# The last level of a triangular inverse in two visits over both column groups, and the values copied by ScalarE and scaled by GpSimd

## What was changed

The last level is done in two visits in place of three: first all 16 products beside the diagonal, into one bank, with the two value heads of a block in turns on the two groups of 64 output partitions; then, after the next head's key products, all 16 corner products in the same manner. ScalarE copies the values of each value head out of PSUM in one instruction without scaling; GpSimd multiplies them by nk2 in place, in SBUF, the second head's behind the scaled decays. VectorE's product for r = 1 is gone, and ScalarE's order between the copies and the exponentials is another. The first solve of a head waits for GpSimd's second product (g_vs). The list of semaphores, counts of waits, the lines ahead of the loop and those of the last head are left out below.

```diff
...
@@ -804,7 +804,7 @@
                 pe.wait_ge(fl["a_sk"], 2 * n + 1)
                 pe.wait_ge(fl["v_ck"], 2 * n + 2)
                 if n:
-                    pe.wait_ge(fl["v_vs"], n)
+                    pe.wait_ge(fl["a_vs"], 2 * n)
                 for t in range(NT):
                     dst = tiles(X)[:, t, :] if n else ps[:, 5 + t // 4 * 2, (t % 4) * P:(t % 4 + 1) * P]
                     last = mm(dst, kT[:, n % 2, t, :], kT[:, n % 2, t, :], start=True, stop=True)
@@ -878,9 +878,7 @@
                 if m:
                     pe.wait_ge(fl["v_R"], 6 * h + 2 * (m - 1) + b + 1)
                 else:
-                    pe.wait_ge(fl["a_vs"], h + 1 if h + 1 < NK else NK + 1)
-                    if h + 1 < NK:
-                        pe.wait_ge(fl["v_vs"], h + 1)
+                    pe.wait_ge(fl["g_vs"], 2 * h + 2)
                     pe.wait_ge(fl["a_p3"], 2 * h + 2)
                 for r in range(R):
                     last = mm(ps[:, b, r * D:(r + 1) * D], PT[:, r * NT + 4 * b + m, :], vs[:, r, 4 * b + m, :],
...
@@ -1031,44 +1029,32 @@
                         if u == U - 1:
                             last.then_inc(fl["p_p2"], 1)
 
-            def beside_64(u):
-
-                return mm(ps[64:P, u // 8, u % 8 * 64:(u % 8 + 1) * 64], MT[0:64, u, 64:P], T64c[0:64, u, :],
-                          start=True, stop=True)
-
-            def block_of_128(u):
-
-                return mm(ps[0:64, u // 8, u % 8 * 64:(u % 8 + 1) * 64], U3s[64:P, u, :], PT[64:P, u, 64:P],
-                          start=True, stop=True)
-
-            def first_beside_64(n):
+            def beside_64(n):
 
                 pe.wait_ge(fl["v_tt"], 2 * n + 2)
                 pe.wait_ge(fl["a_p2"], 2 * n + 2)
                 if 0 < n < NK - 1:
                     pe.wait_ge(fl["v_add"], 8 * n - 5)
-                for u in range(8):
-                    last = beside_64(u)
-                last.then_inc(fl["p_u3"], 1)
-
-            def second_beside_64_and_first_of_128(n):
-
-                pe.wait_ge(fl["a_u3"], 2 * n + 1)
+                for i in range(NT):
+                    for r in range(R):
+                        u = r * NT + i
+                        last = mm(ps[(1 - r) * 64:(2 - r) * 64, 0, i * 64:(i + 1) * 64], MT[0:64, u, 64:P], T64c[0:64, u, :],
+                                  start=True, stop=True)
+                        if i == NT - 1:
+                            last.then_inc(fl["p_u3"], 1)
+
+            def blocks_of_128(n):
+
+                pe.wait_ge(fl["a_u3"], 2 * n + 2)
                 if n == 0:
                     pe.wait_ge(fl["v_ss"], 2)
-                for u in range(8):
-                    beside = beside_64(8 + u)
-                    if u == 7:
-                        beside.then_inc(fl["p_u3"], 1)
-                    block = block_of_128(u)
-                block.then_inc(fl["p_p3"], 1)
-
-            def second_of_128(n):
-
-                pe.wait_ge(fl["a_u3"], 2 * n + 2)
-                for u in range(8, U):
-                    last = block_of_128(u)
-                last.then_inc(fl["p_p3"], 1)
+                for i in range(NT):
+                    for r in range(R):
+                        u = r * NT + i
+                        last = mm(ps[r * 64:(r + 1) * 64, 1, i * 64:(i + 1) * 64], U3s[64:P, u, :], PT[64:P, u, 64:P],
+                                  start=True, stop=True)
+                        if i == NT - 1:
+                            last.then_inc(fl["p_p3"], 1)
 
             gate_and_up(0)
             gate_and_up(1)
@@ -1177,12 +1163,11 @@
             for b in range(B):
                 project_gates(0, 0, b)
             turn_values(0, 0)
-            first_beside_64(0)
+            beside_64(0)
             turn_values(0, 1)
             for b in range(B):
                 project_gates(0, 1, b)
             key_squares(1)
-            second_beside_64_and_first_of_128(0)
 
             for h in range(NK):
                 n, f = h + 1, h + 2
@@ -1191,7 +1176,7 @@
                 if middle:
                     key_products(n)
                 if scan:
-                    second_of_128(h)
+                    blocks_of_128(h)
                 if middle:
                     query_products(n)
                 if h == NK - 1:
@@ -1263,9 +1248,8 @@
                     blocks_of_64(n)
                     output_products(h, 4, 7)
                     turn_values(n, 1)
-                    first_beside_64(n)
+                    beside_64(n)
                     output_products(h, 7, NT)
-                    second_beside_64_and_first_of_128(n)
                 elif middle:
                     project_values(n, 0)
                     project_values(n, 1)
...
@@ -1443,24 +1426,12 @@
                 row = cv_slot(2 + r).rearrange("p b s -> p (b s)")
                 fn(row, row, ACT.Silu).then_inc(fl["a_sv"], 1)
 
-            def values(n, a):
-
-                if a == 0:
-                    act.wait_ge(fl["p_vt"], 2 * n + 1)
-                    act.wait_ge(fl["g_nk"], n + 1)
-                    if n:
-                        act.wait_ge(fl["p_o"], 8 * n)
-                for t in range(4 * a, 4 * a + 4):
-                    last = fn(vs[:, 0, t, :], tiles(Y)[:, t, :], ACT.Copy, scale=nk2[:, n % 2, t:t + 1])
-                if a:
-                    last.then_inc(fl["a_vs"], 1)
-
-            def last_values():
-
-                act.wait_ge(fl["p_vt"], 2 * NK)
-                for t in range(NT):
-                    last = fn(vs[:, 1, t, :], tiles(X)[:, t, :], ACT.Copy, scale=nk2[:, (NK - 1) % 2, t:t + 1])
-                last.then_inc(fl["a_vs"], 1)
+            def values(n, r):
+
+                act.wait_ge(fl["p_vt"], 2 * n + r + 1)
+                if n:
+                    act.wait_ge(fl["p_o"], 8 * n)
+                fn(vs[:, r], tiles((Y, X)[r]), ACT.Copy).then_inc(fl["a_vs"], 1)
 
             def first_states(h, b):
                 act.wait_ge(fl["p_w"], 6 * h + b + 1)
@@ -1540,12 +1511,12 @@
 
             def beside_64(n, a):
                 act.wait_ge(fl["p_u3"], 2 * n + a + 1)
-                fn(U3s[64:P, 8 * a:8 * a + 8], ps[64:P, a, :].rearrange("p (u c) -> p u c", u=8),
+                fn(U3s[64:P, 8 * a:8 * a + 8], ps[(1 - a) * 64:(2 - a) * 64, 0, :].rearrange("p (u c) -> p u c", u=8),
                    ACT.Copy).then_inc(fl["a_u3"], 1)
 
             def blocks_of_128(n, a):
                 act.wait_ge(fl["p_p3"], 2 * n + a + 1)
-                fn(PT[0:64, 8 * a:8 * a + 8, 64:P], ps[0:64, a, :].rearrange("p (u c) -> p u c", u=8),
+                fn(PT[0:64, 8 * a:8 * a + 8, 64:P], ps[a * 64:(a + 1) * 64, 1, :].rearrange("p (u c) -> p u c", u=8),
                    ACT.Copy).then_inc(fl["a_p3"], 1)
 
             row_squares(1)
...
@@ -1677,25 +1648,22 @@
                     blocks_of_32(n, 1)
                 if middle:
                     values(n, 0)
-                    if not ahead:
-                        values(n, 1)
                     beside_32(n, 0)
                     beside_32(n, 1)
-                    if ahead:
-                        values(n, 1)
                     blocks_of_64(n, 0)
                     blocks_of_64(n, 1)
                     silu_value(n, 1)
                 if ahead:
                     decays(f, 0)
+                    values(n, 1)
                 if middle:
                     beside_64(n, 0)
+                    beside_64(n, 1)
                 if middle and not ahead:
-                    last_values()
+                    values(n, 1)
                 if ahead:
                     decays(f, 1)
                 if middle:
-                    beside_64(n, 1)
                     blocks_of_128(n, 0)
                     blocks_of_128(n, 1)
 
@@ -2140,14 +2108,6 @@
                     stt(total[:, t, :], yg[:, a, :], pick[:, t, j:j + 1], total[:, t, :], ALU.mult,
                         ALU.add).then_inc(sm["m_used"], 1)
 
-            def second_values(n):
-
-                dve.wait_ge(fl["p_vt"], 2 * n + 2)
-                dve.wait_ge(fl["g_nk"], n + 1)
-                if n:
-                    dve.wait_ge(fl["p_o"], 8 * n)
-                tt(vs[:, 1], tiles(X), nk2[:, n % 2].unsqueeze(2).broadcast_to([P, NT, P]), ALU.mult).then_inc(fl["v_vs"], 1)
-
             def solve_start(n):
                 dve.wait_ge(fl["d_b"], 32 * (n + 1))
                 if n == 0:
...
@@ -2329,7 +2288,6 @@
                     turned_beside(n)
                     add_outputs(h, 2, 4)
                     key_scales(f)
-                    second_values(n)
                     add_outputs(h, 4, 5)
                     add_outputs(h, 5, 7)
                 elif middle:
@@ -2398,6 +2356,12 @@
                     tt(dec[:, r], dec[:, r], gates[:, 2 * f + r, 0, :].unsqueeze(2).broadcast_to([P, NT, P]),
                        ALU.add).then_inc(fl["g_mask"], 1)
 
+            def scaled_values(n, r):
+
+                pool.wait_ge(fl["g_nk"], n + 1)
```

(25 more changed lines are left out.)

## The program it belongs to

```python
q, k, v = silu(conv(xn @ W_qkvz))            # causal convolution of 4 taps
q, k = l2norm(q) * 128 ** -0.5, l2norm(k)
g = cumsum(-exp(A_log) * softplus(a + dt_bias))   # per chunk
M = -tril((k * beta) @ k.T * decay, k=-1)
T = solve_triangular(eye - M, eye, lower=True)
v_new, k_cumdecay = T @ (v * beta), T @ (k * beta * exp(g))
for each chunk:
    attn = tril(q_i @ k_i.T * decay_i)
    vn = v_i - kcd_i @ state
    out = q_i * exp(g_i) @ state + attn @ vn
    state = state * exp(g_last) + (k_i * exp(g_last - g_i)).T @ vn
x = rmsnorm(out * silu(z)) @ W_out
```

## Baseline

| what | value |
|---|---|
| median of 3 runs | 1544.82 us |
| span of the profiled execution | 1542.9 us |
| TensorE (PE) busy | 1508.1 us, 98% |
| TensorE weight loads (PEld) | 1061.0 us, 69% |
| VectorE (DVE) busy | 1089.5 us, 71% |
| ScalarE (ACT) busy | 818.1 us, 53% |
| GpSimd (POOL) busy | 450.5 us, 29% |
| share of TensorE in the chain that ended last | 92% |

### One profiled run, no edit

One profiled execution on the slowest core, in us unless ns is written; L12 is line 12 of the kernel. 1 busy time (PEld: TensorE's weight loads), 2 busy tenths in 40 slices (PEclk: granted clock), 3 DMA queues, 4 the chain that ended last, 5 costly groups with the idle time before them and its releaser, 6 DMA issues.

```text
span 1542.9 us, 29091 instructions
## 1 busy us (share of the span) xinstructions
PE 1508.1 (98%) x10826; PEld 1061.0 (69%) x10826; DVE 1089.5 (71%) x2403; ACT 818.1 (53%) x1744; POOL 450.5 (29%) x295
## 2 busy tenths in 40 slices
PE   6999999999998999899999999999999999999988
PEld 4666666767656775667767767767767767667667
DVE  5364545465366435588888888888888888888875
ACT  3444445344423334675675665665665665665652
POOL 1000000006024003343543542542642642641611
PEclk9999999999999999999999999999999999999999
DMA  4343443223144433414424424334424334334311
GB/s 136 99 150 96 157 126 107 64 62 130 51 131 128 121 115 115 105 54 122 108 60 121 106 64 121 99 71 120 103 67 119 92 79 119 92 79 117 85 33 35
DMA packets 235850, 152.60 MB, mean 99 GB/s; under 512 B 162176, under 2 KB 205184, under 8 KB 235712
## 3 DMA queue, kind: packets, MB, share of 16 engines
q1 hardware_dynamic: 232640, 142.35, 33.7%
q0 software_dynamic: 3072, 8.39, 1.7%
HBM read 102.72 MB, written 43.78 MB: 95 GB/s over the span
## 4 chain that ended last, share of the span: by engine, by line
PE 92%; DVE 3%; issue 2%; POOL 1%; DMA 1%; ACT 1%; SPq 0%; POOLq 0%; DVEq 0%; ACTq 0%
PE ps L982 7%; PE ps L844 7%; PE ps L605 7%; PE ps L865 7%; PE ps L700 4%; PE ps L630 4%; PE ps L1118 4%; PE ps L734 4%; PE ps L919 3%; PE ps L886 3%; PE ps L620 3%; PE ps L772 3%; PE ps L782 3%; PE ps L896 3%; PE ps L1141 3%; PE ps L918 3%
## 5 line engine op out<-in xcount | busy, mean ns | idle before, releaser
L2426 POOL TENSOR_TENSOR qg<-qT,Ebc 128x1024 f32<-128x1024 f32 x32 | 74.7, 2356 | 289.2 <-PE ps L919 270.6
L1992 DVE SCALAR_TENSOR_TENSOR cv<-ps,cw,cv 128x1022 f32<-128x1022 f32 (+2 forms) x96 | 122.7, 1279 | 18.9 <-ACT cv L1407 15.0
L1474 ACT ACTIVATE vs<-ps 128x256 f32<-128x256 f32 x128 | 49.0, 383 | 150.2 <-PE ps L886 146.1
L2003 DVE SCALAR_TENSOR_TENSOR cv<-ps,cw,cv 128x1022 f32<-128x1022 f32 (+2 forms) x96 | 122.6, 1277 | 4.6 <-ACT cv L1439 2.2
L865 PE MATMUL ps<-xnT,gz 128*128 128x512 f32 x256 | 121.1, 597 | 2.7 <-DVE MT L2036 2.1
L982 PE MATMUL ps<-wout,xT 128*128 128x256 f32 x480 | 120.7, 394 | 1.3 <-DVE total L2129 1.3
L605 PE MATMUL ps<-xrT,cv 128*128 128x512 f32 x256 | 117.8, 593 | 1.1 <-ACT xrT L1304 0.8
L844 PE MATMUL ps<-xnT,gv 128*128 128x512 f32 x256 | 117.6, 603 | 0.5
L1367 ACT ACTIVATE we<-ps,bias 128x128 f32<-128x128 f32 (+3 forms) x128 | 65.7, 525 | 98.2 <-DVE bias L1812 98.2
L2129 DVE SCALAR_TENSOR_TENSOR total<-ps,rr,total 128x256 f32<-128x256 f32 x240 | 110.3, 480 | 9.2 <-PE ps L982 4.0
L1808 DVE TENSOR_TENSOR ps<-ps,causal_neg 128x128 f32<-128x128 f32 x128 | 37.4, 292 | 105.2 <-PE ps L630 105.2
(11 more groups left out here) (266 smaller groups left out, 3567.8 us busy)
## 6 DMA issues: line engine op xcount, KB each, us to landing
xs_dram<-zeros SPq DMA_DIRECT2D x16, 1024.0 KB, 7.6
dec<-grow_dram SPq DMA_DIRECT2D x32, 512.0 KB, 4.8
Ebc<-erow_dram SPq DMA_DIRECT2D x32, 512.0 KB, 5.1
cv<-in_wqk SPq DMA_DIRECT2D x16, 512.0 KB, 3.6
keys_dram<-T64c SPq DMA_DIRECT2D x15, 512.0 KB, 3.3
sz<-keys_dram SPq DMA_DIRECT2D x60, 128.0 KB, 3.0
xn<-xs_dram SPq DMA_DIRECT2D x47, 128.0 KB, 2.1
ys_dram<-yg SPq DMA_DIRECT2D x47, 128.0 KB, 2.0
```

Source lines behind the costliest of these rows:

```text
L1992: ins = stt(row, pair(bank)[:, :, 0:S - k], cw[:, f, i, TAPS - 1 - k:TAPS - k], row, ALU.mult, ALU.add)
L2003: ins = stt(row, pair(bank)[:, :, 0:S - k], cw[:, n, 2 + r, TAPS - 1 - k:TAPS - k], row, ALU.mult, ALU.add)
```

## Timing with the edit

The edit cost 1.1% of the run time.

The changed kernel took 1560.91 us (median; 1559.87 to 1562.78) against 1545.99 us in the same runs: a ratio of 1.0111, 95% interval 1.0096 to 1.0126. It is 15 us slower.

What follows compares the result with a forecast made beforehand. TensorE, busy 98% of the span, was taken as the bound. Its 17 us gain turns into a wait for GpSimd; 14 heads times 0.3 us loses about 4 us, first and last heads cancelling: 1549 us, range 1539 to 1558.

Steps and rivals of the forecast that it cites:

- The overlap of the column groups: TensorE's last inverse level: column groups overlap even on the same rows; two new visits take 2.14 us, saving about 1.1 per head.
- The gain eaten by a wait for GpSimd: At a head's first solve: TensorE's gain, 17 us in all, turns into a wait for GpSimd's values; start some 0.3 us later.
- the sum stopped at the solve: ScalarE copies, second exponential and GpSimd products added up to the first solve, near 1051.3; 14 heads times 0.3 us lost.
- the direction: Whole kernel: slower by over 0.2%, chance 0.55; within 0.2%, 0.25; faster by over 0.2%, 0.20.
- The first and last heads: At both ends of the run of heads: their effects on the time about cancel.
- VectorE's relief: VectorE loses a 1.2 us product that stands behind the key scales, so the scales come no sooner.

## Review

### Why the prediction was wrong

**Shown: the main cause is the expert gathers, issued too late from GpSimd's queue.** At the end of every odd turn GpSimd starts four transfers that gather rows of the expert layer, and VectorE adds the first of these rows in the even turn that follows; turn h runs from the first solve of head h to that of head h + 1. With the gathers alone moved ahead of the scaled decays, the changed kernel took 1547.0 us instead of 1560.9; with the gathers alone pushed 3.2 us back, the kernel before took 1563.1 us instead of 1544.6. In the trace of the changed kernel the first gather stands 3.03 us later against the turn's first solve than before, VectorE's wait for the gathered rows grew from 0.8 to 24.0 us in all, and of turns 1 to 13 only the even ones, in which VectorE comes to freshly gathered rows, are long: 60.09 to 61.92 us beside 58.59. Their excess is 364.47 - 6 x 58.59 = 12.9 us. Turn 14, which is shorter and uses freshly gathered rows too, took 56.31 us, and 53.83 with the gathers moved ahead: 2.5 more. That these two come to the 15.4 us by which the span grew is chance: the rest, 3.7 us lost over 13 turns, 0.46 gained in turn 14 without the late gathers and 3.27 us of lead before turn 1, happens to cancel.

**The overlap of the column groups: right.** The prediction took, from products spread over four column groups, that two groups on the same rows would run side by side, and each visit would take 1.07 us. In the changed kernel they took 1.08 and 1.07 us for 32 records each, from their start to that of the next products (1047.39 to 1048.47 and 1051.63 to 1052.70). The Trainium skill, TensorEngine Tiling (Array Packing), section Key Properties, says that different tiles can load weights and multiply in parallel; the trace agrees, with 32 records in the time that 16 took in one group.

**The gain eaten by a wait for GpSimd: right, and in its size.** The prediction added ScalarE's copies, the second exponential and two GpSimd products, and found the first solve of a head 0.3 us later per turn. The odd turns grew from 58.30 to 58.59 us, and with the gathers moved turns 1 to 13 all took 58.58 or 58.59. TensorE waits 0.97 us for the scaled values. Counted from the first product beside the diagonal, the solve starts 8.33 us on in place of 8.15; the other 0.1 us lies between the first solve and the third (13.53 in place of 13.42 us). The two visits with the old way of the values took 1531.9 us, so the gain was there to be had.

**The step that failed: the sum stopped at the solve.** "14 heads times 0.3 us is about 4 us lost" followed the new GpSimd products, and the second exponential that comes later, only as far as the solve that waits for them. What stands behind them in GpSimd's queue was put at nothing, without a reason given. But the gathers come behind them in an odd turn and had almost no slack: the kernel before already waited 0.8 us for the rows in one turn, and with the gathers 3.03 us later the waits in the even turns 2 to 14 were 2.5 to 4.4 us. In VectorE's queue the add of these rows, which TensorE's solves don't read, then held up the states, the solver's steps and the residuals, and those hold TensorE: the states started 0.8 us behind the start of an add that had waited 2.63 us. The Trainium skill, Perfetto Trace Analysis, section Tensor Engine Instruction (MATMUL, LD_WEIGHTS), says that ScalarE, VectorE and GpSimd are strict FIFO (each works through its queue in order); the trace agrees, with these states behind that add. So the measured 1560.9 us lies outside the range of 1539 to 1558. The forecast of 1549 us fits the kernel with the gathers on time, which took 1547.0 us. A slower kernel was forecast, but of the 15 us by which it is slower 14 go with the gathers, which the forecast did not hold: that the direction came out as said was for the most part luck.

**The first and last heads: not settled.** The prediction let them cancel. In the profiled executions the changed kernel reached the first solve of turn 1 3.27 us ahead (697.75 against 701.02). But 2.24 us of that were there at TensorE's first product for the values of head 0 (602.00 against 604.24), where nothing is changed yet, and the changed kernel with the gathers moved, which runs the same code up to turn 1, was only 0.30 us ahead (700.72). So most of the lead is a difference between executions. Turn 14 lost 2.02 us (56.31 against 54.29), and its gathers cost more than that.

**VectorE's relief: right that it brings nothing ahead of the key scales.** The prediction said that VectorE loses a product that stands behind the key scales, so that these come no sooner. VectorE had 15 us less to do (1089.5 to 1074.4), and the scaled decays still waited for the key scales, 87.4 us in all. What was left unsaid is that this product has a price where it stands: with the two visits and the old way of the values, TensorE's key products wait 0.39 us for it in a turn, and the visits brought 0.63 us of 1.08.

**Not settled either.** With the three visits put back and the values' new way kept, the kernel took 1562.4 us, but there a wait of 0.61 us a turn for ScalarE's copy took the place of part of the wait for the gathers (VectorE waited 16.4 us for the rows in place of 24.0). An order of GpSimd's queue that hides the values product as well wasn't tried.

### What to carry to other kernels

Work that is added to an engine with much idle time, or a wait that moves there, delays the entries behind it in that engine's queue: list them to the end of the turn, transfers among them, and ask of each how long before its use it lands now. Here one product of 1.85 us and a wait of 1.30 us for a later exponential made the gathers late. A transfer whose source is ready early belongs in front of a known wait of its issuing engine, where it costs nothing (here 5 us of issuing went into a wait of 6.00 us). When turns of a loop differ, measure them one by one: the period of two pointed to the gathers, while the mean only said that each turn was 1.28 us longer.

### What the runs showed of the hardware

The time from issue to landing of the same gathers differed with when they were issued: a median of 3.2 us before, 4.4 after, 4.5 when they were pushed back, and 2.8 when they were moved ahead. That added to the lateness; what they met on the way wasn't looked into. GpSimd's product of 128 x 1024 took 1897 ns on average whether it scaled decays or values, and as long before as after, so these means show no slowing by VectorE; a power (pow) of only 128 x 8 took 1.65 us, nearly as long.
